# Group norm, linear attention and layer norm on eight cores: loads of 8 KB rows, last scores behind the projections, last stores in halves

## The diff under test

- Input loads hold 4 groups (8 KB of each partition's row) instead of 2 (4 KB); the last four groups of half 1 come as one load of 2 groups and two of 1. The groups behind which VectorE normalises a group of half 0 move accordingly.
- The variance of the group means is one instruction instead of two; the counts on its semaphore shift.
- The scores of pairs 58 and 59 run behind all projections instead of inside the last pair's; VectorE's order of sums and reciprocals in the last pairs changes; two small tiles of the last pair lie in PSUM; the closing zero products go.
- The mixing products use three banks that are free sooner, and the first output tile takes the high parts first.
- The third-to-last group is added and stored in channel halves; ScalarE and VectorE order their last steps differently.
- Numbers of clock-keeping products change: 14 to 18 before the group norm sums of half 1, 1 to 4 zero products behind them, 5 and 5 to 2 and 8 in the last scores.

```diff
-LGROUPS = 2
-LOADS = CH * GROUPS // LGROUPS
+LGROUPS = 4
 LQ = 8
 EARLY = 14
 LATE = 3
-DVE_EARLY_AT = {4: 3, 8: 7, 12: 11}
+DVE_EARLY_AT = {9: 3, 17: 7, 25: 11}
 FIRST_PART = 28
+LOADS = ([(0, g, LGROUPS) for g in range(0, GROUPS, LGROUPS)] + [(1, g, LGROUPS) for g in range(0, FIRST_PART, LGROUPS)]
+         + [(1, FIRST_PART, 2), (1, FIRST_PART + 2, 1), (1, FIRST_PART + 3, 1)])
...
-        m_ps = ps[:, 0:3, :].rearrange("p m (j d) -> p m j d", j=CH)
+        m_ps = [ps[:, i, :].rearrange("p (j d) -> p j d", j=CH) for i in (2, 6, 7)]
+        last_rstd_ps, last_factor_ps = (ps[:, 6, i * 2 * HEADS:(i + 1) * 2 * HEADS].rearrange("p (t h) -> p t h", t=2)
+                                        for i in range(2))
...
-            for n in range(LOADS):
-                c, g = n // (LOADS // CH), n % (LOADS // CH) * LGROUPS
+            for n, (c, g, size) in enumerate(LOADS):
                 if n >= LQ:
 
                     sp.wait_ge(loaded[n % LQ], n // LQ * 16)
-                sp.dma_start(xr[:, c, g:g + LGROUPS, :].rearrange("p g t -> p (g t)"),
-                             x_half[:, c, g * GPIX:(g + LGROUPS) * GPIX]).then_inc(loaded[n % LQ], 16)
+                sp.dma_start(xr[:, c, g:g + size, :].rearrange("p g t -> p (g t)"),
+                             x_half[:, c, g * GPIX:(g + size) * GPIX]).then_inc(loaded[n % LQ], 16)
...
-                if g >= 2:
+                if 2 <= g < GROUPS - 1:
                     store(g - 2)
+
+            def store_half(g, c):
+                sp.dma_start(y_group[g][:, c, :], x_again(g)[:, c, :]).then_inc(last_stored, 16)
+
             last = GROUPS - 1
-            for c in range(CH):
-                sp.wait_ge(last_ready, c + 1)
-                sp.dma_start(y_group[last - 1][:, c, :], x_again(last - 1)[:, c, :]).then_inc(last_stored, 16)
+            sp.wait_ge(late_added, 1)
+            store_half(last - 2, 0)
+            sp.wait_ge(last_ready, 1)
+            store_half(last - 1, 0)
+            sp.wait_ge(last_ready, 2)
+            store_half(last - 1, 1)
+            sp.wait_ge(late_added, 2)
+            store_half(last - 2, 1)
             for b in range(2):
                 px = slice(b * GPIX // 2, (b + 1) * GPIX // 2)
                 sp.wait_ge(last_ready, CH + CH * (b + 1))
                 sp.dma_start(y_group[last][:, :, px], x_again(last)[:, :, px]).then_inc(last_stored, 16)
             sp.wait_ge(stored[0], (GROUPS // 2 - 1) * 16)
-            sp.wait_ge(stored[1], (GROUPS // 2 - 1) * 16)
-            sp.wait_ge(last_stored, (CH + 2) * 16)
+            sp.wait_ge(stored[1], (GROUPS // 2 - 2) * 16)
+            sp.wait_ge(last_stored, (2 * CH + 2) * 16)
...
-            def half_stats(c, loads):
-
-                for i in loads:
-                    n = c * (LOADS // CH) + i
-                    dve.wait_ge(loaded[n % LQ], (n // LQ + 1) * 16)
-                    for g in range(i * LGROUPS, (i + 1) * LGROUPS):
-                        dve.bn_stats(stats[:, c, g, :], xr[:, c, g, :]).then_inc(stats_done, 1)
+            def half_stats(c, groups):
+
+                for g in groups:
+                    for n, (half, first, size) in enumerate(LOADS):
+                        if (half, first) == (c, g):
+                            dve.wait_ge(loaded[n % LQ], (n // LQ + 1) * 16)
+                    dve.bn_stats(stats[:, c, g, :], xr[:, c, g, :]).then_inc(stats_done, 1)
...
-                dve.wait_ge(gn_dve, 8 * c + 3)
-                dve.tensor_tensor(gsq[:, i], gdev[:, i], gdev[:, i], ALU.mult).then_inc(gn_dve, 1)
-                dve.wait_ge(gn_dve, 8 * c + 4)
-                dve.tensor_tensor(gvar[:, i], gsq[:, i], mv[:, c, 1:2], ALU.add).then_inc(gn_dve, 1)
+                dve.wait_ge(gn_dve, 7 * c + 2)
+                dve.tensor_scalar(gvar[:, i], gdev[:, i], gdev[:, i], mv[:, c, 1:2], ALU.mult, ALU.add).then_inc(gn_dve, 1)
...
+            def last_inverse(p):
+
+                dve.wait_ge(std_ready, p + 1)
+                std = kv[p % KVR][:].rearrange("p t (a h d) -> p t a h d", a=2, d=DK)[:, :, :, :, NR]
+                dve.reciprocal(last_rstd_ps, std[:, :, 0, :])
+                dve.reciprocal(rstd_of(p, 1), std[:, :, 1, :]).then_inc(inverse_ready, 1)
+
...
-                dve.tensor_tensor(factor_of(p), rstd_of(p, 0), rstd_of(p, 1), ALU.mult).then_inc(last_factor, 1)
+                factors = last_factor_ps
+                dve.tensor_tensor(factors, last_rstd_ps, rstd_of(p, 1), ALU.mult).then_inc(last_factor, 1)
...
-                sum_squares(p)
                 evacuate_tiles(p + 1)
                 inverse(p - 1)
+                sum_squares(p)
+                sum_tiles(p + 1)
                 inverse(p)
-                sum_tiles(p + 1)
-                inverse(p + 1)
+                last_inverse(p + 1)
                 scale_last_v(p + 1)
 
             def mix():
 
-                dve.wait_ge(sums_done, 1)
+                dve.wait_ge(scored, PAIRS)
...
+                output_before_last(g - 1, 0)
                 inverse_half(1)
-
-            def output_before_last(g):
+                output_before_last(g - 1, 1)
+
+            def output_before_last(g, c):
 
                 dve.wait_ge(t_ready, g + 1)
                 dve.wait_ge(x_biased, CH)
-                for c in range(CH):
-                    xg = x_again(g)[:, c, :]
-                    dve.scalar_tensor_tensor(xg, t_ps[g % 2][:, c, :], cols[:, 3, c:c + 1], xg, ALU.mult, ALU.add
-                                             ).then_inc(last_ready, 1)
+                xg = x_again(g)[:, c, :]
+                dve.scalar_tensor_tensor(xg, t_ps[g % 2][:, c, :], cols[:, 3, c:c + 1], xg, ALU.mult, ALU.add
+                                         ).then_inc(last_ready, 1)
...
-            half_stats(0, range(8, GROUPS // LGROUPS))
+            half_stats(0, range(16, GROUPS))
             group_mean(0)
-            half_stats(1, range(0, 1))
             group_var(0)
-            half_stats(1, range(1, 2))
             group_scale(0)
-            for i in range(2, GROUPS // LGROUPS):
-                half_stats(1, range(i, i + 1))
-                if i in DVE_EARLY_AT:
-                    early_normalise(DVE_EARLY_AT[i])
-                if i == FIRST_PART // LGROUPS - 1:
+            for g in range(GROUPS):
+                half_stats(1, [g])
+                if g in DVE_EARLY_AT:
+                    early_normalise(DVE_EARLY_AT[g])
+                if g == FIRST_PART - 1:
                     aggregate_part()
-                if i == FIRST_PART // LGROUPS:
+                if g == FIRST_PART + 1:
                     place_part()
...
                     act.activation(ostd[:, i, two], omv[:, i, two, 1], ACT.Sqrt, bias=eps[:, 2:3]).then_inc(last_std, 1)
-                    if b == 0:
-                        gain_bias(g - 2, [0])
+                    gain_bias(g - 2, [b])
                     act.wait_ge(last_rstd, b + 1)
                     for t in (2 * b, 2 * b + 1):
                         ins = act.activation(z[i][:, t, :], z[i][:, t, :], ACT.Copy, scale=orstd[:, i, t:t + 1])
                     ins.then_inc(z_last, 1)
-                    if b == 0:
-                        gain_bias(g - 2, [1])
...
+                    if g == GROUPS - 3:
+                        ins.then_inc(late_w, 1)
+                    elif c == CH - 1:
                         ins.then_inc(w_ready, 1)
...
+            def late_residual(g, c):
+                pool.wait_ge(late_w, c + 1)
+                pool.wait_ge(reloaded[g % NRE], (g // NRE + 1) * 16)
+                xg = x_again(g)[:, c, :]
+                pool.tensor_tensor(xg, xg, wout[g % 2][:, c, :], ALU.add).then_inc(late_added, 1)
+
+            for g in range(GROUPS - 3):
                 residual(g)
                 if GROUPS - 7 <= g < GROUPS - 3:
                     n = g - (GROUPS - 7)
                     add_bias(GROUPS - 2 + n // CH, n % CH)
+            for c in range(CH):
+                late_residual(GROUPS - 3, c)
...
-                    if t == 0 and p == PAIRS - 1:
-                        scores(p - KVR + 1)
-                        scores(p - KVR + 2)
...
-                                       start=False, stop=False, skip_group_check=True)
+                                       start=False, stop=p == PAIRS - 1 and t == 1, skip_group_check=True)
...
+                    if g == 0 and t == 0:
+
+                        pe.wait_ge(mix_act, 1)
+                        pe.matmul(out, hi(0, 0)[:, px], m_hi[:, 0, :], start=True, stop=False)
+                        pe.matmul(out, lo(0, 0)[:, px], m_hi[:, 0, :], start=False, stop=False)
+                        pe.wait_ge(mix_act, 2)
+                        pe.matmul(out, hi(1, 0)[:, px], m_hi[:, 1, :], start=False, stop=False)
+                        pe.matmul(out, lo(1, 0)[:, px], m_hi[:, 1, :], start=False, stop=False)
+                        pe.wait_ge(mix_parts, 1)
```

(87 more changed lines are left out.)

## The computation

```python
x = x + attention(group_norm(x))          # x: (8, 256, 128, 128) f32

def group_norm(v, G=32, eps=1e-5):        # statistics over 8 channels x 128 x 128 pixels
    ...
def attention(x, Wq, bq, Wk, bk, Wv, bv, gK, bK, gV, bV, g_ln, b_ln):
    xs = tokens(x)                        # (n = 16384, c = 256)
    qk_in = xs + sine_pos_embed
    q, k = heads(qk_in @ Wq.T + bq), heads(qk_in @ Wk.T + bk)      # 8 heads of 32
    v = heads(xs @ Wv.T + bv)
    k, v = _ln(k, gK, bK), _ln(v, gV, bV)
    scores = einsum('bhnd,bhne->bhde', k, v) / n                   # 32 x 32 for each head
    out = einsum('bhnd,bhde->bhne', q, scores)
    return back(_ln(out + out, g_ln, b_ln))
```

## Where the time went without the edit

| | |
|---|---|
| time, median of 3 | 399.78 us (399.64 to 399.95) |
| profiled execution | 399.47 us, span 397.7 us (cores 395.6 to 397.7) |
| granted clock of the cores | 0.931 to 0.949 |
| PE, DVE, ACT, POOL busy | 86%, 80%, 73%, 60% |
| DMA busy share, rate, 0 to 50 us | 0.96, 300 GB/s |
| the same, 50 to 58 us | 1.01, 332 GB/s |
| granted clock in 50 to 58, 58 to 70, 70 to 255 us | 0.71, 0.64, 0.99 |

### One profiled run, no edit

One profiled execution on the slowest core, in us unless ns is written; L12 is line 12 of the kernel. 1 busy time (PEld: TensorE's weight loads), 2 busy tenths in 40 slices (PEclk: granted clock), 3 DMA queues, 4 the chain that ended last, 5 costly groups with the idle time before them and its releaser, 6 DMA issues.

```text
span 397.7 us, 7937 instructions; the slowest of 8 cores (395.6 to 397.7 us)
## 1 busy us (share of the span) xinstructions
PE 343.0 (86%) x2932; PEld 225.1 (57%) x2932; DVE 317.5 (80%) x702; ACT 291.7 (73%) x581; POOL 239.6 (60%) x256
## 2 busy tenths in 40 slices
PE   2521366999999999999999999989999999999981
PEld 2411122455555555555555555547899999999971
DVE  0888887798878878788787887885888889888883
ACT  1043996699888888888888655631799999999991
POOL 1542365378676776767767656540166667766792
PEclk9955566899999999999999999999999999999997
DMA  7999993255555555555555555568589999999635
GB/s 204 326 325 325 323 323 88 42 102 96 78 85 80 90 85 76 86 78 89 85 79 87 78 89 85 78 161 230 158 236 304 276 305 305 300 300 292 219 141 184
DMA packets 40230, 68.54 MB, mean 172 GB/s; under 512 B 2656, under 2 KB 19552, under 8 KB 40192
## 3 DMA queue, kind: packets, MB, share of 16 engines
q1 hardware_dynamic: 40144, 67.92, 68.8%
q0 software_dynamic: 48, 0.13, 0.1%
HBM read 51.13 MB, written 16.90 MB: 171 GB/s over the span
## 4 chain that ended last, share of the span: by engine, by line
PE 51%; ACT 22%; DMA 14%; DVE 5%; issue 4%; SPq 2%; POOL 0%; DVEq 0%
DMA x_image<-x_dram 14%; PE ps L1077 14%; PE ps L1079 13%; PE ps L1078 13%; ACT sq L864 10%; ACT kv L890 10%; PE ps L1107 9%; ACT ostd L861 2%; DVE orstd L631 1%; SPq L354 1%; DVE obn L623 1%; PE ps L1062 1%; DVE sq L618 0%; DVE kv L533 0%; PE ps L1126 0%
## 5 line engine op out<-in xcount | busy, mean ns | idle before, releaser
L523 DVE TENSOR_TENSOR kv<-ps,kvtab 128x992 f32<-128x992 f32 x63 | 74.9, 1191 | 35.2 <-PE ps L1079 34.4
L1077 PE MATMUL ps<-wkv_hi,x_image 128*128 128x496 f16 x256 | 97.3, 380 | 6.5 <-POOL x_image L971 6.5
L1078 PE MATMUL ps<-wkv_lo,x_image 128*128 128x496 f16 x256 | 96.7, 378 | 0.0
L1079 PE MATMUL ps<-wkv_hi,x_image 128*128 128x496 f16 x256 | 96.6, 377 | 0.0
L810 ACT ACTIVATE sq<-kv 128x992 f32<-128x992 f32 x63 | 64.9, 1031 | 37.6 <-DVE kv L523 36.2
L547 DVE TENSOR_REDUCE ssum<-sq 128x32 f32<-128x992 f32 x63 | 71.1, 1130 | 0.0
L1126 PE MATMUL ps<-sq,x_image 128*128 128x256 f16 x256 | 69.8, 273 | 0.2 <-DVE sq L602 0.2
L1127 PE MATMUL ps<-sq,x_image 128*128 128x256 f16 x256 | 69.8, 273 | 0.0
L1128 PE MATMUL ps<-sq,x_image 128*128 128x256 f16 x256 | 69.8, 273 | 0.0
L987 POOL TENSOR_TENSOR kv<-kv,factor 128x512 f32<-128x512 f32 x63 | 66.0, 1048 | 4.9
L993 POOL TENSOR_TENSOR x_image<-x_image,kv 128x1024 f32<-128x1024 f32 x23 | 54.2, 2357 | 22.9 <-ACT kv L890 22.5
(11 more groups left out here) (144 smaller groups left out, 485.7 us busy)
## 6 DMA issues: line engine op xcount, KB each, us to landing
x_image<-x_dram SPq DMA_DIRECT2D x57, 512.0 KB, 11.3
kvtab<-vrow_dram SPq DMA_DIRECT2D x64, 248.0 KB, 5.8
y_dram<-x_image SPq DMA_DIRECT2D x23, 512.0 KB, 6.2
kv<-x_dram SPq DMA_DIRECT2D x4, 512.0 KB, 8.2
y_dram<-kv SPq DMA_DIRECT2D x4, 512.0 KB, 5.9
kvtab<-x_dram SPq DMA_DIRECT2D x3, 512.0 KB, 5.8
y_dram<-kvtab SPq DMA_DIRECT2D x3, 512.0 KB, 5.1
y_dram<-x_image SPq DMA_DIRECT2D x4, 256.0 KB, 4.1
```

Source lines behind the costliest of these rows:

```text
L523: dve.tensor_tensor(kept_places(kv[q][:]), heads(kv_ps[p % KVPS]), heads(kvtab[p % TABR][:, :, 0:KV]), ALU.add).then_inc(kv_evac, 1)
L1077: pe.matmul(out, hi(c, g)[:, px], wkv_hi[:, c, :], start=c == 0, stop=False)
L1078: pe.matmul(out, hi(c, g)[:, px], wkv_lo[:, c, :], start=False, stop=False)
L1079: return pe.matmul(out, lo(c, g)[:, px], wkv_hi[:, c, :], start=False, stop=c == CH - 1)
```

## Measured

Run time went down by 1.2%.

| | before | after |
|---|---|---|
| time | 399.77 us | 394.9 us (394.78 and 395.07) |
| ratio, 95% interval | | 0.9879 (0.9855 to 0.9902) |
| profiled execution, its span | 399.47, 397.7 us | 394.78, 393.0 us |
| spans of the cores | 395.6 to 397.7 us | 392.1 to 393.0 us |
| granted clock, 58 to 70 us (slowest core) | 0.64 | 0.85 |

The change makes the kernel 1.2% faster, 4.8 us. Executions in which two or four cores ran at a granted clock of 0.79 to 0.89 (421 to 454 us) are left out of the comparison.

What follows compares the result with a forecast made beforehand. The prediction took full DMA engines to bound the load and ScalarE the unchanged output stage (285 to 384 us). Its terms, -0.1 - 1.1 - 1.7 = -2.9 us of 399.8, gave 396.9 us, range 394.8 to 399.6.

Steps and rivals of the forecast that it cites:

- end of the statistics: Group norm input: loads end about 1.0 us sooner, VectorE ends 4.0 us behind the last load instead of 1.3; +1.7 us.
- from there to the first evacuation of K and V (variance, clock): Step into the projections: removed squaring counted at 0.5 us, higher granted clock less three more filler products at -1.3 us.
- the long stretch of the projections: Projections ahead of the last pair: not among the four stretches the prediction called touched, so it gave no term.
- last pair, mixing and first output tile: Mixing step behind the last pair: moved scores start the mask 0.8 us sooner, first output tile -0.3; stage -1.1 us.
- tail: End of kernel: halved residual lets the last store go near 391.5 us instead of 393.9; counted -1.7 us.
- The variance: Group norm, half 1: the single squaring of 1.13 us goes with its round trip; counted as 0.5 us saved.
- The clock: Before the first projections: eighteen clock-keeping products instead of fourteen raise the granted clock; less three more filler products, -1.3 us.
- a backlog of VectorE's statistics: End of load: four groups land at once, VectorE then owes eight statistics of 0.64 us, a normalisation of 0.7, an aggregate of 0.9.
- a sooner mask: Last pair: two pairs' scores, 1.15 us, leave the projections; later work takes back part; the mask begins 0.8 us sooner.
- The 0.3 us for the first output tile: Mixing step: the first output tile needs the low parts later; -0.3 us.

## Review

### Why the prediction was right in direction and range, and wrong in its stages

The forecast was 396.9 us with a range of 394.8 to 399.6, and the kernel took 394.9 us, 4.8 us less than before where 2.9 were forecast. The direction was right, and the time lies 0.1 us inside the range. That it lies inside is in part luck: two stages were missed by 1.8 and 1.2 us with opposite signs, and a third came out right although one of its two terms was too low and the other too high.

| stretch | forecast | measured, by the medians |
|---|---|---|
| end of the statistics | +1.7 | -0.1 |
| from there to the first evacuation of K and V (variance, clock) | -1.8 | -1.9 |
| the long stretch of the projections | 0 | -0.4 |
| last pair, mixing and first output tile | -1.1 | +0.1 |
| tail | -1.7 | -2.1 |

**The main cause is two changes of a few lines.** With the variance in two instructions again the kernel loses 2.8 us of the 4.8 (ratio 0.9949 to the kernel before, instead of 0.9879). With the tail as before it loses 2.0 us (ratio 0.9928). With loads of 4 KB rows (0.9870) or the scores back inside the last projections (0.9880) it loses nothing that can be measured, although these two carry the change's name. With the old clock keeping it loses 0.3 us in time, inside its interval, and 0.8 us in the stage. Each of these is what a part is worth in the kernel after; that 2.8 and 2.0 add up to 4.8 is a coincidence, since the parts are not additive.

**The variance was counted far too low.** The prediction saw the squaring of one element per partition take 1.13 us, had no reason for it, and counted 0.5 us for its removal; put back, the two steps cost 2.8. The rows of the kernel before, GpSimd and then VectorE on the slowest core, show why:

```profile
64.88 2.26 POOL L971 TENSOR_TENSOR x_image<-u,x_image 128x512 f16<-128x512 f32 x2 [0.91 <-ACT x_image L785]
```

```profile
65.84 0.15 DVE L447 COPY gmean<-ps 128x1 f32<-128x1 f32 x1
...
67.19 0.16 DVE L451 TENSOR_TENSOR gvar<-gsq,mv 128x1 f32<-128x1 f32 x1
```

Between these two lies the squaring, 1.13 us from 66.03 on. GpSimd's pair of operations ends at 67.14 us and the squaring at 67.16. The copy, which reads PSUM, had passed while GpSimd worked; the squaring reads two SBUF operands and did not. Cores 0, 3 and 5, which show a step of about 1.1 us here, are the three slowest of the kernel before (397.5 to 397.7 us). With the two steps put back into the new kernel the stall hit seven of eight cores (0.5 and 1.1 us, each up to the end of one of GpSimd's operations). The one-step variance reads one SBUF tensor and takes its other two operands as scalars per partition: 0.27 us on all eight cores, on seven of them with GpSimd at work. The Trainium skill, SBUF — State Buffer, under "SBUF: two separate sides", describes this: VectorE and GpSimd share one pair of SBUF ports as an exclusive lock, which a VectorE operation with two SBUF inputs needs against a GpSimd operation that reads SBUF, and whoever comes second waits for the whole instruction. The traces agree with that rule: the squaring ended 0.02 us behind GpSimd's operation, and the copy did not wait.

The other five cores of the kernel before met the same pair of GpSimd's operations one or two steps later. On core 7 the shift took 1.08 us instead of 0.16. On cores 1, 2, 4 and 6 both steps of the variance took 0.16 us, and the first normalisation behind them waited, 1.53 us for two operations instead of 0.73. Core 1, GpSimd and VectorE:

```profile
65.45 2.27 POOL L971 TENSOR_TENSOR x_image<-u,x_image 128x512 f16<-128x512 f32 x2 [0.91 <-ACT x_image L785]
```

```profile
64.75 0.16 DVE L449 TENSOR_TENSOR gsq<-gdev 128x1 f32<-128x1 f32 x1
...
66.66 1.53 DVE L493 TENSOR_SCALAR u<-x_image,grstd,gshift 128x256 f32<-128x256 f32 x2
```

This operation reads one SBUF tensor, so one SBUF input alone does not make a VectorE operation safe from GpSimd: where the wait falls depends on when a core's statistics end.

**A stall of 1.2 us cost 2.8 because TensorE waits for it.** With the two steps back TensorE stood 1.32 us for the variance on seven cores. On the slowest it had also stood 2.45 us a little earlier, its granted clock fell to 1.2 GHz, and from the end of the first low f16 part of half 1, which the projections wait for, to the first evacuation it took 3.8 us instead of 1.35; three more cores took 2.6 us there. The metric is the slowest core, so one core that loses its clock sets it.

**The clock was counted too high by itself.** The prediction gave the clock a term of its own, -1.3 us, and the clock did rise: 0.57 before and 1.00 after between 64.5 and 72.5 us on the slowest cores. But with 14 products instead of 18 and one filler instead of four the stage lost only 0.8 us. The variance step has a share in the clock as well, since it keeps TensorE from standing. How the 1.9 us of this stage split in the kernel before is not shown, as the one-step variance was not tried there alone: on its cores 1, 2, 4 and 6, which had no long step in the variance, the clock was at 1.2 GHz from 65 or 66 us on all the same, and they needed 7.9 to 8.3 us from the statistics to the first evacuation, like the 8.0 to 8.5 of cores 0, 3 and 5. The time that TensorE stands does not settle the clock by itself either: those four cores had stood 1.2 to 1.7 us ahead of the sums and lost it, and one core of the run with 14 products had stood 3.35 us and kept it.

**The statistics did not end later: this step failed by most, 1.8 us.** The prediction took the last big load to land 3.1 us ahead of the end of all loads, that is at 60.4 us by the end of the loads before and at 59.4 with the 1.0 us that it guessed for longer rows, and let a backlog of VectorE's statistics follow. (Its own parts, 5.1, 0.7 and 0.9 us less 3.1, give an end 3.6 us behind the last load and not the 4.0 that it used.) The backlog was right in length (57.65 to 64.54 us, 6.9 us), but the landing was at 57.65. The mistake was to take the last load's landing, 63.5 us, for the pace of all loads: in the kernel before the rate was already down to 103 GB/s from 59.5 to 63 us (332 from 50 to 58), so most of the bytes had landed, and its VectorE had been busy without a gap of over 0.5 us from 57 us on. So it was mostly VectorE's own work that set the end of the statistics, before and after, and the term was -0.1 us instead of +1.7. Longer rows do load faster, 341 GB/s instead of 327 between 20 and 50 us on core 0, but the statistics end only 0.4 us sooner for it than with 4 KB rows in the new kernel, and the time did not move.

**The last pair gave nothing.** The prediction took two scores, 1.15 us, out of the way of the last evacuation, let later work take part of that back, and counted 0.8 us for a sooner mask. The evacuation did start 1.2 us sooner against its neighbours, but from the evacuation of pair 62 to the mask it took 10.15 us instead of 9.87. ScalarE's program has the root of pair 62 in front of the squares of pair 63, and VectorE's new order puts the sum for that root behind the last evacuation, so the squares start 2.8 us after the evacuation's start instead of 0.7. With the squares moved ahead of the root the stretch is 9.15 us, 0.7 less than before and near the forecast; the time was 0.4 us lower, inside its interval. The 0.3 us for the first output tile were forecast and 0.2 measured.

**The tail was right.** Forecast -1.7 us, measured -2.1 us in its two stretches and 2.0 us when undone. The reason was the forecast one: the last residual was one operation of 2.35 us, the store of 512 KB waited for it and the other stores queued behind, so the last was issued at 393.9 us; in halves it is issued by 389.5.

What stays open: 0.4 us in the long stretch of the projections was not tried by itself. It is most likely the rest of the low clock at its start: between 70 and 74 us seven cores had a granted clock of 0.54 to 0.77 before, and all had 1.00 after. Undoing the fine end of the loads alone, and the one-step variance alone in the kernel before, were not tried either.

### What to carry to other kernels

Look at small VectorE instructions that take far longer than their neighbours, put GpSimd's rows beside them, and see whether both end together. On a serial chain between two stages, write operations on one element per partition so that they read one SBUF tensor and scalars, or read PSUM; those did not wait here, while one of 128x256 with a single SBUF tensor did. Before pricing a faster load, look whether the engine that consumes it already works without a gap. When an engine's order is changed, follow the new order through every engine that waits for it: a moved sum can delay another engine's next instruction by more than was gained. In a tail, halve the operation in front of the store queue, since each store behind it waits too.

### What the runs showed of the hardware

- A VectorE operation on one element per partition took 0.16 us, or 0.5 and 1.07 to 1.13 us when GpSimd was in an operation on SBUF of 1.13 us; it ended within 0.03 us of the end of one of GpSimd's operations. In the kernel after the next VectorE step with two SBUF inputs, the shift, still shows it: 0.44 us instead of 0.16, up to 67.19 us, where GpSimd's pair ends at 67.17 (core 7).
- A VectorE TENSOR_SCALAR on 128x256 with one SBUF tensor took 1.21 us instead of 0.41 on four cores of the kernel before when GpSimd was in its pair of operations, and ended 0.15 us behind the pair (core 1).
- The same instructions left TensorE's granted clock in different states on the cores of one chip. With the variance in two steps, four cores that had stood 2.0 to 2.45 us and then 1.32 us needed 1.3 to 2.5 us more up to the first evacuation than three that had stood 0.9 to 1.4 us and then 1.32 us. With 14 clock-keeping products one core stood 3.35 us and kept 2.4 GHz; in the kernel before four cores fell to 1.2 GHz having stood 1.2 to 1.7 us.
- Between 20 and 50 us loads of 8 KB rows ran at 338 to 342 GB/s on the eight cores, those of 4 KB rows at 323 to 331 in the kernel before and 324 to 328 in the kernel after with 4 KB rows, with the DMA share at 1.00 or 1.01 in all three.
